# The first graph-convolution product of a fused GNN/LSTM kernel, computed from fp16 halves instead of fp32

**Profile.** The page is one execution under the profiler, slowest core; times in us unless marked ns, Lnnn a source line. Parts: engine busy times, 40 slices in busy tenths (PEclk is TensorE's granted clock), DMA queues, the critical chain, the costliest instruction groups (busy, mean ns, idle before and its releaser), DMA issues.

```text
span 774.5 us, 15447 instructions
## 1 busy us (share of the span) xinstructions
PE 742.4 (96%) x5287; PEld 499.0 (64%) x5287; DVE 685.7 (89%) x1748; ACT 645.8 (83%) x1342; POOL 140.8 (18%) x119
## 2 busy tenths in 40 slices
PE   8999899988999999999999999999999999999993
PEld 7777444454577667766775676668666866656782
DVE  3999987788799999999999999999999999888698
ACT  3777699278889988988898989888988898798785
POOL 0000000021202330233023202410141133100123
PEclk9999999999999999999999999999999999999996
DMA  7343000110100030003000300030002000000002
GB/s 255 110 122 95 0 1 0 54 55 1 55 2 2 1 110 1 1 2 110 2 2 1 110 2 1 1 110 1 1 15 97 1 1 28 28 1 1 2 2 108
DMA packets 16050, 28.87 MB, mean 37 GB/s; under 512 B 2288, under 2 KB 3440, under 8 KB 15728
## 3 DMA queue, kind: packets, MB, share of 16 engines
q1 hardware_dynamic: 15984, 28.02, 11.1%
HBM read 19.62 MB, written 8.39 MB: 36 GB/s over the span
## 4 chain that ended last, share of the span: by engine, by line
PE 53%; DVE 21%; ACT 20%; issue 4%; POOL 1%; DVEq 0%; ACTq 0%; POOLq 0%
PE ps L521 52%; ACT gbuf_x L792 5%; ACT gbuf_y L792 5%; DVE z L1006 3%; ACT z L792 3%; DVE lst_y L977 3%; ACT gbuf_x L805 2%; DVE z L1091 2%; PE ps L682 2%; ACT z L818 1%; DVE cell_x L1031 1%; DVE gbuf_x L1025 1%; DVE gbuf_x L1020 1%; DVE gbuf_x L1038 1%; ACT z L805 1%
## 5 line engine op out<-in xcount | busy, mean ns | idle before, releaser
L521 PE MATMUL ps<-z,W 128*128 128x256 f16 (+2 forms) x1872 | 311.8, 319 | 6.6 <-DVE z L1047 6.1
L521 PEld LDWEIGHTS ps<-z,W 128*128 128x128 f16 x1872 | 178.7, 98 | 111.9 <-DVE z L1047 9.1
L792 ACT ACTIVATE gbuf_x<-ps,gbias 128x512 f32<-128x512 f32 (+2 forms) x194 | 119.7, 670 | 5.4 <-PE ps L521 5.3
L792 ACT ACTIVATE gbuf_y<-ps,gbias 128x256 f32<-128x256 f32 (+1 forms) x252 | 114.5, 502 | 8.8 <-PE ps L521 8.7
L521 PE MATMUL ps<-hst_y,W 128*128 128x256 f16 (+1 forms) x840 | 114.5, 286 | 0.0
L792 ACT ACTIVATE z<-ps,gbias 128x336 f32<-128x336 f32 (+2 forms) x178 | 92.1, 579 | 12.2 <-PE ps L521 11.8
L521 PEld LDWEIGHTS ps<-hst_y,W 128*128 128x128 f16 x840 | 81.7, 98 | 21.1 <-DVE hst_y L1047 0.5
L521 PE MATMUL ps<-hst_x,W 128*128 128x512 f16 (+2 forms) x312 | 60.6, 343 | 0.2 <-DVE hst_x L1047 0.2
L1124 POOL TENSOR_TENSOR lmv_x<-lmv_x,minus_half 128x8 f32<-128x8 f32 x16 | 28.5, 1783 | 167.8 <-DVE lmv_x L997 167.8
L521 PE MATMUL ps<-z,hst_x 128*128 (+1 forms) x128 | 55.2, 593 | 1.7 <-ACT z L777 1.7
L521 PE MATMUL ps<-gbuf_y,hst_x 128*128 128x512 f16 x219 | 52.5, 379 | 2.5 <-DVE gbuf_y L873 2.5
(11 more groups left out here) (156 smaller groups left out, 1379.6 us busy)
## 6 DMA issues: line engine op xcount, KB each, us to landing
gbuf_y<-in_xn_dram SPq DMA_DIRECT2D x32, 256.0 KB, 2.7
z<-in_xn_dram SPq DMA_DIRECT2D x32, 256.0 KB, 3.2
out_dram<-z SPq DMA_DIRECT2D x32, 256.0 KB, 2.0
gbuf_x<-in_WihT_dram SPq DMA_DIRECT2D x1, 1024.0 KB, 5.3
gbuf_x<-in_WhhT_dram SPq DMA_DIRECT2D x1, 1024.0 KB, 7.3
hst_x<-in_W1T_dram SPq DMA_DIRECT2D x1, 128.0 KB, 2.3
hst_x<-in_W2T_dram SPq DMA_DIRECT2D x1, 128.0 KB, 2.8
wg<-in_Wg_dram SPq DMA_DIRECT2D x2, 64.0 KB, 2.5
```

The lines of the kernel that those rows point to most:

```text
L521: return pe.matmul(o, w, m, start=start, stop=stop, skip_group_check=True)
L792: a(gate_buf(u, q), gate_bank(g, u, q), ACT.Tanh if q == "g" else ACT.Sigmoid, bias=gbias[:, at:at + 1], scale=scale).then_inc(g_a[t], 1)
```

**Old kernel.**

- time, median of 3 runs: 775.83 us (775.75 to 776.27)
- profiled execution, its time / its span: 776.41 us / 774.5 us
- PE busy: 742.4 us (96%)
- PE weight loads busy: 499.0 us (64%)
- DVE busy: 685.7 us (89%)
- ACT busy: 645.8 us (83%)
- POOL busy: 140.8 us (18%)
- chain that ended last, by engine: PE 53%, DVE 21%, ACT 20%, issue 4%, POOL 1%

**Computes.**

```python
x = _layernorm(x + _L0_gnn_ref(x, adj, ...))        # two batch norms over all 128*128 rows
# _L1_gnn_ref:
h = relu(einsum('ts,bsh->bth', adj, x @ Wg0 + bg0))
h = relu(einsum('ts,bsh->bth', adj, h @ Wg1 + bg1))
for p in range(1, 5):                               # windows of p time steps, one LSTM for each p
    wins = h[:, :nw * p, :].reshape(Bv * nw, p, Hd)
    last = _lstm_last(Wih[p-1], Whh[p-1], bih[p-1], bhh[p-1], wins)
    h = h.at[:, idx, :].set(last.reshape(Bv, nw, Hd))
x = _layernorm(x + h)
```

**Modification.**

`x1` is split: `x1h` casts it to fp16 (ACT for chunks 1 and 3, DVE for 0 and 2), and `x1l` subtracts that from `x1` (POOL for chunk 3, DVE for 0 to 2). Both are written into `z[:, 0, ...]`, where `yT` has read its group. `agg1` becomes three fp16 matmuls for each batch (`paired_products`) with `adjh`, which holds `adj` times 64, and the copies out of PSUM divide by 64. All lists of steps are new, and `AWAY` moves steps between engines. Shown are the loop lists of PE, DVE and POOL, `AWAY` and the code; the first and last lists and ACT's changed likewise.

```diff
 PE_LOOP = """
-    agg1.0 agg1.1 agg1.2 agg1.3 input.310 input.311 input.320 lin1.0 lin1.1 hidden.320 norm1.0 input.321 norm1.1
-    hidden.321 lin2.0 lin2.1 input.330 hidden.330 lin1.2 agg2.0 input.331 hidden.331 lin1.3 norm1.2 input.410
-    lin2.2 agg2.1 input.411 norm1.3 input.420 lin2.3 agg2.2 hidden.420 agg2.3 input.421 hidden.421 input.110
-    input.430 hidden.430 input.111 input.431 hidden.431 input.112 input.113 input.440 hidden.440 input.210
-    input.441 hidden.441 input.211 norm2.0 norm2.1 input.220 hidden.220 norm2.2 input.221 hidden.221 norm2.3"""
+    agg1.0 agg1.1 agg1.2 agg1.3 input.310 input.311 input.320 lin1.0 lin1.1 lin1.2 norm1.0 hidden.320 lin2.0
+    norm1.1 input.321 hidden.321 lin2.1 lin1.3 norm1.2 input.330 hidden.330 norm1.3 input.331 hidden.331 lin2.2
+    agg2.0 lin2.3 agg2.1 input.410 agg2.2 input.411 agg2.3 input.420 hidden.420 input.421 hidden.421 input.430
+    input.110 hidden.430 input.111 input.431 hidden.431 input.112 input.113 input.440 hidden.440 input.210
+    input.441 hidden.441 input.211 norm2.0 norm2.1 input.220 hidden.220 norm2.2 norm2.3 input.221 hidden.221"""
...
 DVE_LOOP = """
-    c1.310 Lagg1.0 Lagg1.1 h.310 hi.310 lo.310 Llin1.0 h.311 hi.311 Llin1.1 ig.320 lo.311 cell.320 sum1.0 sum1.1
-    Lagg1.2 h.320 fc.321 ig.321 cell.321 lo.320 stats1.0 stats1.1 h.321 fc.330 Llin2.0 ig.330 Llin2.1 cell.330
-    Llin1.2 lo.321 moments1.0.a h.330 Lagg1.3 hi.330 fc.331 lo.330 ig.331 cell.331 sum1.2 h.331 agg2.0 lo.331
-    c1.410 Llin1.3 Llin2.2 sum1.3 h.410 moments1.0.b c1.411 hi.410 lo.410 Llin2.3 h.411 hi.411 lo.411 ig.420
-    moments1.0.c fc.420 agg2.1 cell.420 agg2.2 moments1.0.e agg2.3 h.420 hi.420 fc.421 stats1.2 ig.421 cell.421
-    apply1.0 h.421 stats1.3 lo.421 ig.430 h.110 hi.110 fc.430 c1.111 cell.430 lo.110 moments1.1.a h.111 hi.111
-    moments1.1.b h.430 moments1.1.c ig.431 c1.112 lo.111 fc.431 cell.431 h.112 c1.113 h.431 fc.440 hi.112 h.113
-    lo.431 ig.440 lo.112 cell.440 lo.113 h.440 c1.210 lo.440 ig.441 h.210 cell.441 sum2.0 sum2.1 moments1.1.e
-    stats2.0 h.441 c1.211 stats2.1 h.211 fc.220 hi.211 moments2.0.a lo.211 ig.220 moments2.0.b sum2.2 moments2.0.c
-    cell.220 stats2.2 h.220 apply1.2 fc.221 moments2.0.e ig.221 sum2.3 stats2.3 cell.221 moments2.1.a moments2.1.b
-    moments2.1.c h.221 hi.221 lo.221 moments2.1.e apply2.2 apply2.3"""
+    Lagg1.0 Lagg1.1 Lagg1.2 h.310 Llin1.0 hi.310 lo.310 h.311 sum1.0 Llin1.1 stats1.0 hi.311 ig.320 sum1.1 stats1.1
+    cell.320 moments1.0.a Llin1.2 moments1.0.b Lagg1.3 moments1.0.c h.320 ig.321 cell.321 sum1.2 stats1.2 Llin1.3
+    h.321 hi.321 moments1.0.e fc.330 Llin2.0 ig.330 apply1.0 cell.330 Llin2.1 sum1.3 h.330 ig.331 cell.331 Llin2.2
+    lo.330 h.331 hi.331 x1h.0 lo.331 Llin2.3 stats1.3 moments1.1.a h.410 moments1.1.b hi.410 c1.411 lo.410
+    moments1.1.c agg2.0 h.411 hi.411 lo.411 agg2.1 agg2.2 ig.420 cell.420 moments1.1.e fc.421 agg2.3 ig.421 h.420
+    apply1.2 hi.420 lo.420 cell.421 c1.110 h.421 hi.421 x1l.0 fc.430 ig.430 lo.421 x1h.2 cell.430 c1.111 x1l.1
+    h.430 h.110 hi.110 h.111 lo.110 hi.111 c1.112 hi.430 ig.431 fc.431 lo.430 c1.113 cell.431 lo.111 h.112 h.431
+    fc.440 h.113 lo.112 ig.440 hi.431 cell.440 lo.431 lo.113 x1l.2 h.440 hi.440 c1.210 lo.440 ig.441 fc.441 h.210
+    cell.441 sum2.0 sum2.1 stats2.0 lo.210 h.441 h.211 stats2.1 fc.220 moments2.0.a moments2.0.b moments2.0.c
+    ig.220 cell.220 sum2.2 moments2.0.e sum2.3 stats2.2 stats2.3 h.220 moments2.1.a fc.221 moments2.1.b ig.221
+    cell.221 moments2.1.c lo.220 h.221 hi.221 moments2.1.e lo.221 apply2.2 apply2.3"""
...
 POOL_LOOP = """
-    c1.311 fc.320 moments1.0.d lo.420 c1.110 lo.430 fc.441 moments1.1.d lo.210 lo.441 moments2.0.d lo.220
-    moments2.1.d"""
+    c1.310 c1.311 fc.320 lo.311 fc.321 lo.320 moments1.0.d lo.321 fc.331 c1.410 moments1.1.d fc.420 c1.211 lo.441
+    moments2.0.d lo.211 x1l.3 moments2.1.d"""
...
 AWAY = {
-    "c1": {"p": {"110", "311", "311+"}},
-    "fc": {"p": {"320", "320+", "321+", "440+", "441"}},
-    "hi": {"a": {"113", "210", "220", "320", "321", "321+", "330+", "331", "411+", "420+", "421", "421+", "430", "431", "431+", "440", "441", "441+"}},
-    "lo": {"p": {"210", "220", "420", "420+", "421+", "430", "441", "441+"}},
+    "c1": {"p": {"211", "310", "311", "311+", "410", "410+"}},
+    "fc": {"p": {"320", "321", "330+", "331", "420", "420+", "421+", "430+"}},
+    "hi": {"a": {"112", "113", "210", "211", "220", "310+", "311+", "320", "330", "330+", "411+", "420+", "421+", "431+", "441", "441+"}},
+    "lo": {"p": {"211", "311", "320", "321", "441", "441+"}},
+    "x1h": {"a": {1, 3}},
+    "x1l": {"p": {3}},
     "agg1": {"a": {0, 1, 2, 3}},
     "lin1": {"a": {0, 1, 2, 3}},
     "lin2": {"a": {0, 1, 2, 3}},
@@ -216,7 +218,7 @@
 ACT_ORDERS = ACT_FIRST, ACT_LOOP, ACT_LAST
 DVE_ORDERS = DVE_FIRST, DVE_LOOP, DVE_LAST
 POOL_ORDERS = POOL_FIRST, POOL_LOOP, POOL_LAST
-THREAD = {"yT": "w", "norm1": "w", "sum1": "w", "stats1": "w", "moments1": "w", "apply1": "w",
+THREAD = {"x1h": "w", "x1l": "w", "yT": "w", "norm1": "w", "sum1": "w", "stats1": "w", "moments1": "w", "apply1": "w",
           "norm2": "y", "sum2": "y", "stats2": "y", "moments2": "y", "apply2": "y"}
 
 
@@ -352,6 +354,8 @@
         yT_a, tr_t, y_d, st_d, mv_d = (sem(n) for n in ("yT_a", "tr_t", "y_d", "st_d", "mv_d"))
         x1_s = {e: sem(f"x1_{e}") for e in "va"}
         agg1_t, lin1_t, lin2_t, agg2_t = (sem(n) for n in ("agg1_t", "lin1_t", "lin2_t", "agg2_t"))
+        x1h_s = {e: sem(f"x1h_{e}") for e in "va"}
+        x1l_s = {e: sem(f"x1l_{e}") for e in "vp"}
         v_s = {e: sem(f"v_{e}") for e in "va"}
         r_s = {e: sem(f"r_{e}") for e in "va"}
         s_s = {e: sem(f"s_{e}") for e in "va"}
@@ -415,6 +419,10 @@
 
         def moments_no(g, h, stage):
             return g * (2 * LAST_STAGE) + (LAST_STAGE * h + stage)
+
+        def x1_pair(g, j):
+
+            return z[:, 0, g * GC + j * CH:g * GC + (j + 1) * CH].bitcast(F16).rearrange("p (l c) -> p l c", l=2)
 
         def cols(j):
             return slice(j * CH, (j + 1) * CH)
@@ -596,12 +604,6 @@
             pe.wait_ge(w_lo, CHUNKS)
             keep_warm(W[:, 0, 0, 0:P], W[:, 0, 0, 0:CH], WARM_NORM2)
             pe.wait_ge(o_cp, CHUNKS)
-
-            def node_products(o, stat, mov, j, first):
-
-                for b in range(CB):
-                    last = mm(o[:, b * P:(b + 1) * P], stat[:, j * CH + b * P:j * CH + (b + 1) * P], mov, first, True)
-                return last
 
             def paired_products(o, stat, mov, first):
 
@@ -685,8 +687,8 @@
 
                         if g > 0:
                             pe.wait_ge(g_a["x"], gate_count(g - 1, unit(2, 2, 1), BANK_GATE[j]))
-                        pe.wait_ge(*chunk_done("apply1", x1_s, g, j))
-                        node_products(o, x1[:, g % 3, :], adj_t, j, True).then_inc(agg1_t, 1)
+                        pe.wait_ge(*chunk_done("x1l", x1l_s, g, j))
+                        paired_products(o, x1_pair(g, j), adjh, True).then_inc(agg1_t, 1)
                     elif kind == "lin1":
 
                         pe.wait_ge(vl_d, chunk_no(g, j))
@@ -818,6 +820,9 @@
                             last = a(x1[:, g % 3, at], xin[:, j, b * P:(b + 1) * P], ACT.Identity,
                                      bias=lmv["x"][:, g % 2, 6, k:k + 1], scale=lmv["x"][:, g % 2, 5, k:k + 1])
                         last.then_inc(x1_s["a"], 1)
+                    elif kind == "x1h":
+                        act.wait_ge(*chunk_done("apply1", x1_s, g, j))
+                        a(x1_pair(g, j)[:, 0, :], x1[:, g % 3, cols(j)], ACT.Copy).then_inc(x1h_s["a"], 1)
                     elif kind == "apply2":
 
                         act.wait_ge(mv2_d, moments_no(g, j // 2, LAST_STAGE))
@@ -832,7 +837,7 @@
                         a(h_out(g, u, 0), folded(gate_buf(u, "g"), u), ACT.Copy).then_inc(hi_s[t]["a"], 1)
                     elif kind == "agg1":
                         act.wait_ge(agg1_t, chunk_no(g, j))
-                        a(opB[:, j, 0, :], ps[:, j, :], ACT.Copy).then_inc(v_s["a"], 1)
+                        a(opB[:, j, 0, :], ps[:, j, :], ACT.Copy, scale=1.0 / WS).then_inc(v_s["a"], 1)
                     elif kind == "lin1":
                         act.wait_ge(lin1_t, chunk_no(g, j))
                         a(opA[:, j, 0, :], ps[:, j, :], ACT.Relu).then_inc(r_s["a"], 1)
@@ -1059,9 +1064,16 @@
                         if g >= 3:
                             dve.wait_ge(stored[j], g * 16 - 16)
                         norm_apply("x", g, x1[:, g % 3, cols(j)], xin[:, j, :], j, mv_d, x1_s["v"])
+                    elif kind == "x1h":
+                        dve.wait_ge(*chunk_done("apply1", x1_s, g, j))
+                        v.tensor_copy(x1_pair(g, j)[:, 0, :], x1[:, g % 3, cols(j)]).then_inc(x1h_s["v"], 1)
+                    elif kind == "x1l":
+                        dve.wait_ge(*chunk_done("x1h", x1h_s, g, j))
```

(76 more changed lines are left out.)

34 lines of the change are left out of this document (12 added, 22 removed).

**Outcome.** The edit cost 1.6% of the run time.

| | before | after |
|---|---|---|
| time, median | 775.8 us (775.3 to 776.3, 5 runs) | 787.7 us (787.2 to 789.2, 5 runs) |
| ratio after / before, 95% interval | | 1.016 (1.0149 to 1.0171) |
| span of the profiled execution | 774.5 us | 785.5 us |
| DVE busy over the span | 685.7 us | 711.8 us |
| PE busy over the span | 742.4 us | 738.9 us |

A forecast was written before the change was run, and what follows sets the result against it. The prediction took PE to bound the loop, with DVE close behind. Of 10.0 us PE saving over eight groups, half would be lost to DVE's near-equal load and the boundary wait, keeping 5 us: 771 us, range 764 to 779.

The forecast's parts named there:

- Where it starts: In a loop turn of before, PE is the full engine, 73.8 of 74.6 us busy, with DVE close behind at 70.1.
- PE's saving: In agg1, a group's product falls from 3.93 us in fp32 to 2.68 in fp16: 1.25 us a group, 10.0 over eight.
- DVE's load: DVE in the loop: 2.9 us casts and subtractions plus 0.7 hi casts, less 1.9 moved to POOL; 71.8 us a turn.
- The boundary: After agg1, input.311 on PE waits 0.72 us for lo.221; a shorter agg1 makes that wait grow unless its steps come earlier.
- The gain: Over the loop, half of PE's saving is kept: about 0.6 us a group, 5 us in all, roughly nothing at the ends.
- The other side: DVE keeps 4.5 us waits beside 71.8 work, POOL's list delays cells: turn 76.3 us, about 784; slower by over 0.2%, chance 0.25.

**Why the prediction was wrong.**

**The outcome.** 771 us was forecast (764 to 779), faster; 787.7 was measured, slower by 1.6%. The main cause is that in the new lists more DVE instructions start while POOL runs a step with two inputs of 336 to 512 columns, and are held up until 0.02 to 0.36 us after its end: 4.26 us of stretched DVE time in 8 instructions of a turn of the loop instead of 1.07 us in 3, and DVE is the fullest engine there (74.1 us busy of 76.65). With those POOL steps replaced by power steps on 1 to 5 columns of about the same length, beside which no DVE instruction was over 60 ns above its usual length, the changed kernel took 765.1 us and the kernel before 770.5. The length had to be kept: with power steps on 8 columns, longer than the steps they stood for, nothing was held up either, but POOL's results came later and the changed kernel took 786.4 us.

**Where it starts.** PE was said to be the full engine in the loop, with DVE close behind. That holds for before (73.8 and 70.1 of 74.6 us). In after DVE is the fuller one, 74.1 against 73.4 of 76.65, and PE is idle 3.2 us of the turn instead of 0.8. With nothing held up PE is the fuller one again, 72.5 of 73.25.

**PE's saving.** Said: the fp32 product of 3.93 us a group becomes 2.68. Measured: 2.85. Right but for 0.17 us a group. That it takes PE's work of a turn to 72.5 us held only with nothing held up (72.54); as it stands PE was busy 73.4 us. What fills PE's busy time by the other 0.9 us was not taken apart.

**DVE's load: the step that failed.** Said: casts and subtractions add 2.9 us, hi casts 0.7, POOL "takes c1 and fc steps worth about 1.9 us off it. Net some +1.7 us", so 71.8 us a turn. Measured: 74.1. The plain work was even less than said: with nothing stretched the two kernels' DVE times are 69.1 and 70.1 us, +1.0. (Leaving out the casts and subtractions took 2.1 us off DVE's busy time, not 2.9.) The other 3 us are held-up time (4.26 less 1.07). The step counted each move to POOL as DVE time saved and gave POOL's steps no price on DVE. Three steps that after has on POOL show the sign: c1.310 and c1.211, which the change moved there, and c1.311, which it left there, are 1.7 us of DVE work (0.50, 0.69 and 0.50), and beside them DVE instructions were held up 0.63, 1.07 and 0.59 us, 2.3 in all. With just these three on DVE the kernel took 780.6 us instead of 787.7, and DVE was busy 73.0 us instead of 74.1. That c1.311 held up nothing in the turn of before shows that the order counts as well as the engine: there it started 0.07 us after a two-input step of DVE, and itself took 1.19 us for 0.91.

The evidence was in the trace of before, had it been asked: POOL's subtraction of 512 columns took 1.56 us on average on one operand and 1.16 on another, and a DVE step of 8 columns took 0.69 us where its form usually takes 0.16.

**The boundary.** Said: the shorter agg1 would uncover the wait for lo.221, and with the equal loads would cost half of the saving. The wait grew by 0.12 us only (0.72 to 0.84). The new one, 0.67 us for the next stage's first subtraction, is made by the two held-up normalisations before it: without stretched time it is gone, while the wait for lo.221 stays at 0.69. With the order of lo.221 and the moments' last step swapped back as before had it the turn changed by 0.2 us. That much of the step was small, not the main thing.

**The gain.** Said: half of the saving is kept, 0.6 us a group, 5 us in all. Without the stretched time on both sides the turn is 73.25 us against 74.07, 0.8 less, and the kernel 5.4 us faster (765.1 against 770.5, each beside its own runs of before, ratios 0.9839 and 0.9926, by which it would be 6.8 us). So the net gain came out near the forecast's 5 us, but only for a kernel that does not pay for POOL's steps; the terms behind it (PE's saving 0.17 us smaller, DVE's added work 0.7 us smaller) each missed a little.

**The other side.** The prediction named a slower way: DVE keeps its 4.5 us of waits on top of 71.8 us of work, the turn is 76.3 us, the kernel 784. (Six turns of 1.7 us on 775.8 make 786.) It also has POOL's longer list hold up the cells, without a price. The turn came out at 76.65, near it, but not by that way. DVE's idle time fell, from 4.5 to 2.5 us, and its busy time rose by more than the sum had.

**How much is the product, how much the lists.** With the new lists and the fp32 product the kernel took 784.6 us (+1.24%), with the fp16 product in them 787.7 (+1.6%). The lists and the homes of the steps carry most. That the held-up time in them is the reason, and not their order, is shown by the changed kernel with the same lists and nothing held up, 765.1 us.

**What stays open.** The power steps that stood in for POOL's leave part of the computation out, and a DVE or PE instruction might depend on the numbers in it; no run tested that, but the DVE forms had their usual lengths beside them (the cell update 417 ns, the normalisation 341). The 765.1, 770.5 and 787.7 us were measured on different chips; by the ratios to before on the same chip the changed kernel gives up 25 us without held-up time and the kernel before 5.7. How much of 22.6 us each held-up instruction is worth was not taken apart, beyond the three c1 steps put on DVE. The power steps take away both sides of the clash, POOL's steps that DVE holds up as well as DVE's that POOL holds up; the two were not told apart, but POOL's busy time stayed the same (20.18 us a turn against 20.28). Whether lists can be found that keep the fp16 product and place POOL's steps beside PSUM reads was not tried. In the lists of before, with the halves' steps placed behind their `apply1`, the fp16 product took 804.3 us, as PE stood 4.2 us a turn for the low half of chunk 2; another placement there was not tried either.
